# Every fourth inflow product moved from VectorE to GpSimd, whole down matmuls, and moments two chunks ahead

## The diff under test

In `layer01` ScalarE copies B of each group of 8 units from PSUM to an SBUF tile `b_copy`, and GpSimd computes the inflow of units 3, 7, 11, ... of each chunk from it, right behind the read-out of the unit two before; VectorE keeps the other 24 of 32. `down` writes the whole bank (16 matmuls) at units 5, 9, ..., where it wrote halves at units 3, 5, 7, ...; VectorE adds the two halves in adjacent units behind it. In `layer0_conv` and `haar_ffn` VectorE computes the moments of a chunk one chunk earlier, ahead of the wait for the reciprocal root from GpSimd, and waits for weights only where it uses them.

```diff
--- before.py
+++ after.py
@@ -166,6 +166,18 @@
     step(NC - 1, 1, False)
 
 
+def steps_ahead(eng, first, step):
+
+
+    first()
+    step(0, 0)
+    with eng.Fori(0, 2) as it:
+        for k in range(2):
+            step(2 * it + 1 + k, (1 + k) % 2)
+    for c in range(5, NC):
+        step(c, c % 2)
+
+
 def tile_of(core, c):
     return lambda i: core.xt[:, c * CT + i, :]
 
@@ -220,6 +232,8 @@
                     norm.normalise(ve, c, k, tile_of(core, c), lambda i: xn[:, k, i, PAD:], xn_ready)
 
                 def update(c, k):
+                    if isinstance(c, int) and c == 0:
+                        core.wait_weights(ve, "l0c")
                     ve.wait_ge(xn_ready, CT * c + CT)
                     ve.wait_ge(conv_ready, c + 1)
                     for h in range(2):
@@ -230,16 +244,17 @@
 
                 def first():
                     moments(0, 0)
+                    moments(1, 1)
                     normalise(0, 0)
 
-                def step(c, k, more):
-                    if more:
-                        moments(c + 1, 1 - k)
+                def step(c, k):
+                    if has(c, 1):
                         normalise(c + 1, 1 - k)
+                    if has(c, 2):
+                        moments(c + 2, k)
                     update(c, k)
 
-                core.wait_weights(ve, "l0c")
-                steps(ve, first, step)
+                steps_ahead(ve, first, step)
 
             @block.tensor
             def _(pe):
...
+        b_copy = core.sbuf(ctx, "l1c_b", [P, 2, CTOK])
...
+        def inflow_of(wait, c, u):
+
+            if u % 4 == 3:
+                wait(fourth_ready, 8 * c + (u + 1) // 4)
+            else:
+                wait(inflow_ready, 24 * c + u + 1 - (u + 1) // 4)
         logits, weights = work_bank[:, 0:CT * E], work_bank[0:E, :]
 
         norm = Norm(core, ctx, "l1c", 1e-6 * 1e-5, 1.0 + 1e-5)
@@ -556,7 +579,7 @@
                     if u % HALF == 0:
                         sp.wait_ge(stored, 16 * (2 * c + p + 1))
                     wait_reuse(sp, decay_ready, UNITS * c + u - RING + 1)
-                    wait_reuse(sp, inflow_ready, UNITS * c + u - RING + 1)
+                    inflow_of(lambda sem, value: wait_reuse(sp, sem, value), c if u >= RING else c - 1, (u - RING) % UNITS)
                     sp.dma_start(lanes[:, u % RING, :, :],
                                  core.scratch[p, first:first + EACH, :, :].unsqueeze(0).to_broadcast([S, EACH, 2, CTOK])
                                  ).then_inc(lanes_loaded[u % RING], 16)
@@ -597,6 +620,14 @@
                     nc.gpsimd.tensor_tensor(read[:, u % READS, :], state[:, u % STATES, :], c_all[:, group(u) % 2, :], ALU.mult
                                             ).then_inc(read_done, 1)
 
+                def fourth(c, u):
+                    if u % 8 == 3:
+                        pool.wait_ge(b_copied, 4 * c + group(u) + 1)
+                    pool.wait_ge(lanes_loaded[u % RING], 16 * (8 * c + u // RING + 1))
+                    wait_reuse(pool, state_ready, UNITS * c + u - DEEP + 1)
+                    nc.gpsimd.tensor_tensor(inflow[:, u % DEEP, :], lanes[:, u % RING, 1, :], b_copy[:, group(u) % 2, :], ALU.mult
+                                            ).then_inc(fourth_ready, 1)
+
                 def add_log(c, p):
                     f = 2 * c + p
                     pool.wait_ge(relu_done, f + 1)
@@ -618,6 +649,8 @@
                     for u in range(UNITS):
                         if has(c):
                             read_out(c, u)
+                        if u % 4 == 1 and has(c):
+                            fourth(c, u + 2)
                         if u == 3 and has(c):
                             add_log(c, 1)
                         if u == 4 and has(c, 1):
@@ -716,7 +749,7 @@
 
                 def flow_in(c, u):
                     if u % 8 == 0:
-                        ve.wait_ge(b_ready, 4 * c + group(u) + 1)
+                        ve.wait_ge(b_copied, 4 * c + group(u) + 1)
                     ve.wait_ge(lanes_loaded[u % RING], 16 * (8 * c + u // RING + 1))
                     wait_reuse(ve, state_ready, UNITS * c + u - DEEP + 1)
                     nc.vector.tensor_tensor(inflow[:, u % DEEP, :], lanes[:, u % RING, 1, :], b_bank[group(u) % 2][:], ALU.mult
@@ -724,7 +757,7 @@
 
                 def scan(c, u):
                     ve.wait_ge(decay_ready, UNITS * c + u + 1)
-                    ve.wait_ge(inflow_ready, UNITS * c + u + 1)
+                    inflow_of(ve.wait_ge, c, u)
                     wait_reuse(ve, read_done, UNITS * c + u - STATES + 1)
                     nc.vector.tensor_tensor_scan(state[:, u % STATES, :], dec_bank[u % 2][:], inflow[:, u % DEEP, :],
                                                  0.0, ALU.mult, ALU.add).then_inc(state_ready, 1)
@@ -737,7 +770,7 @@
                     norm_f.normalise(ve, c, k, tile_of(core, c), lambda i: fxn[:, i, :], fxn_ready)
 
                 def add_experts(c, k, e, h):
-                    ve.wait_ge(fy_ready, 2 * E * c + 2 * e + h + 1)
+                    ve.wait_ge(fy_ready, E * c + e + 1)
                     if e == 0:
                         have(ve, "yb", c, 1)
                     else:
@@ -756,19 +789,20 @@
                 def step(c, k):
                     for u in range(UNITS):
                         if has(c):
-                            if u + 1 < UNITS:
+                            if u + 1 < UNITS and u % 4 != 2:
                                 flow_in(c, u + 1)
-                            elif has(c, 1):
+                            elif u + 1 == UNITS and has(c, 1):
                                 flow_in(c + 1, 0)
                             scan(c, u)
                         elif has(c, 1) and u + 1 == UNITS:
                             flow_in(c + 1, 0)
                         if u == 22 and has(c, 3):
                             router.route(ve, c + 3, 1 - k, logits, logits_ready, [0])
-                        if u in (0, 2) and has(c, 1):
-                            add_experts(c + 1, 1 - k, E - 1, u // 2)
-                        if u >= 4 and u % 2 == 0 and has(c, 2):
-                            add_experts(c + 2, k, u // 4 - 1, u % 4 // 2)
+                        if u == 2 and has(c, 1):
+                            add_experts(c + 1, 1 - k, E - 1, 0)
+                            add_experts(c + 1, 1 - k, E - 1, 1)
+                        if u >= 6 and u % 4 >= 2 and has(c, 2):
+                            add_experts(c + 2, k, u // 4 - 1, u % 4 - 2)
                         if u == 3 and has(c):
                             make_over(c, 1)
                         if u == 3 and has(c, 1):
@@ -856,6 +890,11 @@
                 def soft_log(c, p):
                     nc.scalar.activation(log[:], soft[:], ACT.Ln, bias=core.ones[:, 0:1]).then_inc(log_done, 1)
 
+                def copy_b(c, g):
+                    act.wait_ge(b_ready, 4 * c + g + 1)
+                    wait_reuse(act, fourth_ready, 8 * c + 2 * (g - 1))
+                    nc.scalar.activation(b_copy[:, g % 2, :], b_bank[g % 2][:], ACT.Copy).then_inc(b_copied, 1)
+
                 def copy_c(c, g):
                     act.wait_ge(c_ready, 4 * c + g + 1)
                     wait_reuse(act, read_done, UNITS * c + 8 * (g - 1))
@@ -901,6 +940,10 @@
                             soft_exp(c, 1)
                         if u == 2 and has(c):
                             soft_log(c, 1)
+                        if u in (5, 9, 21) and has(c):
+                            copy_b(c, {5: 1, 9: 2, 21: 3}[u])
+                        if u == 28 and has(c, 1):
+                            copy_b(c + 1, 0)
                         if u in (3, 9, 20) and has(c):
                             copy_c(c, {3: 1, 9: 2, 20: 3}[u])
                         if u == 10 and has(c, 1):
@@ -974,7 +1017,8 @@
                     pe.wait_ge(silu_done, c + 1)
                     own = slice(64 * (g % 2), 64 * (g % 2) + 64)
                     if n == 0:
-                        wait_reuse(pe, inflow_ready, UNITS * c + 8 * (g - 1))
+                        wait_reuse(pe, inflow_ready, 24 * c + 6 * (g - 1))
+                        wait_reuse(pe, b_copied, 4 * c + g - 1)
                         nc.tensor.matmul(b_bank[g % 2][:], w_bc[own, 0, :, :], uz[own, k, g // 2, :],
                                          start=True, stop=True).then_inc(b_ready, 1)
                     else:
@@ -1055,10 +1099,10 @@
                     nc.tensor.matmul(h_bank[:], w["l0f_w1"][:, e, f * P:(f + 1) * P], fxc[:, k, :], start=True, stop=True
                                      ).then_inc(h_ready, 1)
 
-                def down(c, e, h):
+                def down(c, e):
                     pe.wait_ge(hidden_ready, TILES * c + FT * e + FT)
-                    wait_reuse(pe, added, CT * (E * c + e) + 2 * h)
-                    for i in (2 * h, 2 * h + 1):
```

(44 more changed lines are left out.)

## The computation

```python
x = x + _L0_conv_ref(_ln_c(x), ...)        # grouped 3-tap convolution
t = t + _L0_ffn_ref(_ln_t(t), ...)         # 8 experts, top 2, 128 -> 256 -> 128
x = x + _L1_conv_ref(_ln_c(x), ...)        # selective scan over 256 tokens, 64 inner channels, 16 states, in 4 channel groups:
                                           #   state_t = exp(delta_t * A) * state_(t-1) + (delta_t * u_t) * B_t
                                           #   y_t     = sum over states of state_t * C_t
t = t + _L1_ffn_ref(_ln_t(t), ...)         # Haar transform, 128 -> 512 -> 128 with GELU
```

## The kernel as it stood

| | us |
|---|---|
| median of 3 runs | 1303.38 (1302.78 to 1305.39) |
| profiled execution, its own time | 1301.25 |
| span of its trace | 1299.4 |

### One profiled run, no edit

One profiled execution on the slowest core, in us unless ns is written; L12 is line 12 of the kernel. 1 busy time (PEld: TensorE's weight loads), 2 busy tenths in 40 slices (PEclk: granted clock), 3 DMA queues, 4 the chain that ended last, 5 costly groups with the idle time before them and its releaser, 6 DMA issues. The chain is left out here.

```text
span 1299.4 us, 16779 instructions
## 1 busy us (share of the span) xinstructions
PE 1013.6 (78%) x4346; PEld 587.8 (45%) x4346; DVE 1008.9 (78%) x2454; ACT 587.5 (45%) x962; POOL 521.8 (40%) x433
## 2 busy tenths in 40 slices
PE   5599878788888878788795574547778589999996
PEld 3355433443434334444342211126656356666665
DVE  5543589989989889999988878845578878777863
ACT  0034546545465464464474454313315245555552
POOL 1101265655656555655655666521240123222200
PEclk9789989888888888898797756558958879999998
DMA  6000587887878779878879899922000000000000
GB/s 192 4 1 1 131 207 185 206 196 181 209 176 211 180 170 209 201 177 204 201 192 221 203 223 239 235 48 89 0 1 1 0 1 1 9 9 8 16 9 17
DMA packets 50759, 154.80 MB, mean 119 GB/s; under 512 B 10370, under 2 KB 12260, under 8 KB 50428
## 3 DMA queue, kind: packets, MB, share of 16 engines
q1 hardware_dynamic: 45904, 149.84, 47.8%
q10 hardware_dynamic: 4780, 4.13, 1.0%
HBM read 143.46 MB, written 10.49 MB: 118 GB/s over the span
## 5 line engine op out<-in xcount | busy, mean ns | idle before, releaser
L597 POOL TENSOR_TENSOR l1c_read<-l1c_state,l1c_c 128x512 f32<-128x512 f32 x256 | 329.5, 1289 | 296.1 <-DVE l1c_state L729 290.8
L729 DVE TENSOR_TENSOR_SCAN l1c_state<-l_dec_bank,l1c_inflow 128x512 f32<-128x512 f32 x256 | 310.3, 1212 | 9.7 <-ACT l_dec_bank L869 9.0
L869 ACT ACTIVATE l_dec_bank<-l1c_lanes,l1c_a_neg 128x510 f32<-128x510 f32 x256 | 175.9, 688 | 208.0 <-DMA l1c_lanes<-scratch 107.0
L1063 PEld LDWEIGHTS l_fy_bank<-w_l0f_w,l0f_hidden 128*128 128x128 f32 x1024 | 138.9, 208 | 124.2 <-issue 75.3
L722 DVE TENSOR_TENSOR l1c_inflow<-l1c_lanes,l_b_bank 128x512 f32<-128x512 f32 x256 | 172.2, 673 | 28.0 <-DMA l1c_lanes<-scratch 20.0
L1063 PE MATMUL l_fy_bank<-w_l0f_w,l0f_hidden 128*128 128x128 f32 x1024 | 157.6, 302 | 43.3 <-DVE xt L747 43.2
L1055 PE MATMUL l_h_bank<-l0f_xc,w_l0f_w 128*128 128x512 f32 x256 | 158.4, 704 | 19.8 <-ACT l0f_hidden L887 19.6
L747 DVE SCALAR_TENSOR_TENSOR xt<-l_fy_bank,l0f_combine,xt 128x128 f32<-128x128 f32 (+1 forms) x256 | 75.7, 336 | 60.6 <-PE l_fy_bank L1063 60.1
L1790 DVE SCALAR_TENSOR_TENSOR xt<-l_y_bank,l3c_combine,xt 128x128 f32<-128x128 f32 (+1 forms) x256 | 72.0, 344 | 50.4 <-PE l_y_bank L1966 48.9
L992 PE MATMUL l_y_bank<-l1c_read,l1c_fold 128*32 128x512 f32 x512 | 87.9, 767 | 28.0 <-POOL l1c_read L597 28.0
L887 ACT ACTIVATE l0f_hidden<-l_h_bank,w_l0f_b 128x512 f32<-128x512 f32 x128 | 86.7, 677 | 50.4 <-PE l_h_bank L1055 50.3
(11 more groups left out here) (257 smaller groups left out, 1672.5 us busy)
## 6 DMA issues: line engine op xcount, KB each, us to landing
l1c_lanes<-scratch SPq DMA_DIRECT2D x256, 512.0 KB, 6.6
scratch<-l1c_delta SPq DMA_DIRECT2D x16, 512.0 KB, 3.1
xt<-in_x SPq DMA_DIRECT2D x8, 256.0 KB, 5.8
w_l0f_w<-in_l0f_w ACTq DMA_DIRECT2D x2, 1024.0 KB
out<-xt SPq DMA_DIRECT2D x8, 256.0 KB, 2.0
w_l3c_w<-in_l3c_w SPq DMA_DIRECT2D x3, 512.0 KB, 4.3
w_l1f_fc<-in_l1f_fc ACTq DMA_DIRECT2D x2, 256.0 KB, 2.8
w_l2c_fuse<-in_l2c_fuse SPq DMA_DIRECT2D x2, 256.0 KB, 2.9
```

Of the source, the lines that this page charges most:

```text
L597: nc.gpsimd.tensor_tensor(read[:, u % READS, :], state[:, u % STATES, :], c_all[:, group(u) % 2, :], ALU.mult).then_inc(read_done, 1)
L729: nc.vector.tensor_tensor_scan(state[:, u % STATES, :], dec_bank[u % 2][:], inflow[:, u % DEEP, :], 0.0, ALU.mult, ALU.add).then_inc(state ...
L869: nc.scalar.activation(images(dec_bank[u % 2][:]), images(lanes[:, u % RING, 0, :]), ACT.Exp, scale=a_neg[:, j:j + 1]).then_inc(decay_read ...
L1063: mm = nc.tensor.matmul(fy_bank[:, i * P:(i + 1) * P], hidden[:, (FT * e + f) % 4, i * P:(i + 1) * P], w["l0f_w2"][:, e, f, :], start=(f = ...
```

## Forecast, written ahead of the run

The prediction took VectorE, busy 93.16 of 100 us, to bound the kernel where scan and experts run together. It summed 1303.4 - 17 (products) - 9 (first layer) - 3 (FFN) + 12 (whole downs) = 1286 us, range 1266 to 1303.

## On the chip

New time over old: 1.021, so slower.

| | before | after |
|---|---|---|
| median, us | 1304.39 (4 runs) | 1333.55 (4 runs, 1327.39 to 1340.40) |
| ratio to before | | 1.021 (95% interval 1.0166 to 1.0255) |
| span of the trace, us | 1299.4 | 1325.6 |

What follows compares the result with a forecast made beforehand.

Steps and rivals of the forecast that it cites:

- VectorE's saved work as the gain of the scan: Scan beside experts: 48 inflow products moved off VectorE lie on the path, 32 us, of which 17 us are kept.
- little slack for a faster pace: Scan beside experts: TensorE (82% busy) and the transfers (0.81) limit the gain, one reason to keep only 17 us.
- Idle time was read as room: Scan: GpSimd's idle time before the read-outs, 84.7 us of 200, has room for 64 products of about 1.29 us.
- the way to the other side: Scan: waits at most of 48 fourth products eat the 17 us, whole-bank waits add 10: 1313 us; chance of slower 0.12.
- The last two chunks: End of the scan: the DMA engines are busy 0.97 of the time, so no gain is counted from products moved there.
- Whole downs: Steps without a scan: about 1 us more for each of 16 experts, counted as 12 us; beside the scan, sums fill the gap.
- Moments two ahead: First layer: hides 9.5 us of root waits, 9 us counted with the later weight wait; FFN of L1 gains about 3 us.

## Afterwards

### Why the prediction was wrong

It forecast 1286 us and the kernel took 1333.55, outside the range of 1266 to 1303 and on the other side.

**The main cause.** The moved products made the scan slower, because GpSimd works in order and three of the eight stand in a part of its order where other engines wait for the result. With the moved products as the only change the kernel took 1319.29 us (ratio 1.0107). With only the products of units 7, 11 and 23 on GpSimd it took 1323.60 (1.0143); with the other five only, 1305.34 (0.9992). A single product per chunk, that of unit 11, with the copies of B took 1327.22 (1.0158), against 1308.26 (1.0035) for the copies alone.

Two places in each chunk hold most of the loss:

- *Unit 7: VectorE waits for the product itself.* It stands behind a root, a delta and a read-out in GpSimd's order. In all eight chunks of the full change the scan starts 0.09 us after its end, and from scan 5 to scan 7 it takes 8.8 us more in the sum of the chunks.
- *Unit 11: VectorE waits for what the product delays.* It stands ahead of the reciprocal root for the normalisation of y and of the shift of the next input. From scan 9 to scan 12 it takes 11.0 us more in the full change, and 10.4 with this one product against the copies alone. The wait for the root is 9.7 us in five chunks of the full change, where before there was less than 1 us.

Together these are 19.7 of the 24.9 us by which the scan stretch grew; the whole downs alone make 1.5 of them. With the products as the only change the same two places hold 15.1 of 16.3 us, and with only the five other products 0.8. Timeline of VectorE in the kernel with the product of unit 11 alone:

```profile
470.92 3.02 DVE L141 TENSOR_SCALAR l1c_y<-l1c_y,l1cy_moments,l1cy_rstd 128x128 f32<-128x128 f32 x4 [1.95 <-POOL l1cy_rstd L134]
```

**The step that failed: VectorE's saved work as the gain of the scan.** The prediction took VectorE's busy share (93.16 of 100 us) for the bound and counted 48 products of 0.67 us, 32 us, as lying on the path, of which it kept 17. The scan stretch grew by 24.9 us instead, so the term is wrong by 42 us and in its sign. It erred in two ways:

- *Relieving the busiest engine freed nothing.* The prediction said that TensorE and the transfers had little slack for a faster pace, and still kept 17 us. With the five harmless products a chunk moved, 27 us of VectorE work, the kernel took 1305.34 us (0.9992). VectorE then waited 8.7 us more for the loads of lanes, 12.4 more for ScalarE's decays and 4.1 more before inflow products than with the copies alone. For the moved products it waited 1.0 us.
- *Idle time was read as room.* GpSimd idled 84.7 us of 200 before its read-outs, but not around units 3 to 5 and 8 to 10, where it makes delta, delta*u, two roots and a scaled and shifted input. There it ran without a gap for 5.9 us and more, and whatever was put in delayed VectorE and TensorE, each of which works in order too.

As the way to the other side the prediction had VectorE waiting at most of the 48 moved products for a GpSimd blocked by late lanes or by its own queue, at 1313 us. The queue was the cause, but not at most of the products: nearly all waits for a product are those of unit 7, and the rest came through the root, which the prediction did not name.

**The last two chunks.** The prediction counted nothing there, since the DMA engines were busy 0.97 of the time. They lost 8.0 us of the 24.9: between 730 and 830 us the DMA share fell to 0.87, so a stretch that looked bound by transfers could still be made longer. The waits at units 7 and 11 fall here too, and TensorE's granted clock in chunk 6 was 0.62 against 0.70; no run separates these.

**Whole downs: right where they were sized, and more than a side cost.** The prediction had up, activation and next up as a chain of 1.92 us that hides a half down, and about 1 us more for each of 16 experts once the halves are joined, 12 us in all. An expert took 0.7 us more (4.55 against 3.84 us), the steps without a scan 12.0. With whole downs alone the kernel took 1318.43 us (1.0124), with its first scan 12.3 us late. Beside the scan they cost 1.9 us in that trace, near the nothing that was forecast.

**Moments two ahead: nearly the size said.** 9 us were forecast for the first layer and 3 for the FFN; the traces show 7.6 and 3.1. No run has this part alone, and from the last scan to the end the seven traces without it took 444.4 to 448.1 us, so the 3.1 is within reach of that scatter.

**What stays open.** The products alone lengthen the scan stretch by 16.3 us and the downs alone by 1.9; together it is 24.9. TensorE's waits for GpSimd's shift, before the turn of the next input, grow in the same way (between 155 and 700 us 26.0 us before, 37.9 with the products alone, 26.5 with the downs alone, 51.0 with both), but no run shows how the two parts act on each other. VectorE's instructions other than the inflow products also took longer: their durations in the scan stretch add up to 543.5 us against 533.3 before, and 537.8 with the products alone. So a part of the loss, at most 10.2 and 4.5 us, may be such stretching and not waiting. That the product of unit 11 alone cost no less than the three together is not explained beyond the overlap of their intervals. Besides the 10.4 us at its own place, its trace holds 6.8 us in chunk 6, where TensorE stayed at half clock; whether the longer idle time before it was the reason is not shown.

### What to carry to other kernels

Before moving work to an engine with idle time, write down its instructions around each slot in order, and ask who waits for the ones behind the slot: here one 1.3 us product ahead of a reciprocal root cost some 16 us over eight chunks, while five products elsewhere cost nothing. Then ask what the busiest engine will wait for once it is relieved: 27 us less work on VectorE came back as 25.2 us of further waits for loads and decays and before inflow products. And where two producers share one single-buffered bank, halves that alternate are a pipeline: joining them puts two dependent steps side by side, 0.7 us an expert here.

### What the runs showed of the hardware

A product of two 128x512 float32 operands takes 1268 ns on GpSimd from SBUF and 678 ns on VectorE with one operand in PSUM, 1.87 times as long. The Trainium skill, "GPSIMD Engine Reference", section "Engine selection", says about twice for operations with two inputs; the trace agrees.

Some of VectorE's operations on SBUF stretch while GpSimd computes. In the kernel after, the subtraction `l0f_shifted` on 128x32 elements takes 0.19 us at 88.93, with GpSimd idle, and 1.15 us at 510.63, with GpSimd at work from 510.27 on:

```profile
88.93 0.19 DVE L339 TENSOR_TENSOR l0f_shifted<-l0f_logits,l0f_top 128x32 f32<-128x32 f32 x1
```

```profile
510.63 1.15 DVE L339 TENSOR_TENSOR l0f_shifted<-l0f_logits,l0f_top 128x32 f32<-128x32 f32 x1
```

```profile
510.27 1.46 POOL L635 TENSOR_TENSOR l1c_relu<-l1c_relu,l1c_log 128x512 f32<-128x512 f32 x1
```

The same holds for the normalisation of y, 3.02 us for four tiles beside two GpSimd operations, where four tiles of `l0f_xn` take 1.12 us with GpSimd idle (at 82.14 in the kernel after). The Trainium skill, "SBUF — State Buffer", section "Who interferes with whom", says that a VectorE instruction with two SBUF inputs contends with a GpSimd instruction that reads SBUF, over a pair of ports that is an exclusive lock. The trace agrees: the subtraction has two SBUF inputs and ends at 511.78, 0.05 us after GpSimd's operation. The inflow products that stayed, with B in PSUM, kept their time (676 ns after, 670 before). With the product of unit 11 alone, the rest of VectorE's work in the scan stretch was busy 2.8 us more than with the copies alone (467.9 against 465.1), while the stretch grew by 17.9: this was a small part of that loss at most.

TensorE's granted clock in chunk 6 was 0.50 (1.2 GHz) after an idle time of 8.63 us and had not risen by the end of the input projections. With the copies alone the idle time was 7.18 us, and the clock, at 0.50 too when it ended, was back at 1.00 (2.4 GHz) before them. In these two traces a delay of 1.3 us elsewhere went with 6.8 us more at this place.
